# A quantised feed-forward on one core: gate and up rounded through int16, the sigmoid table loaded at another place, five product rows raised by ScalarE

## The chip, the cores and the metric

The program runs on one core of a Trainium2 chip. A time is the device time of one execution in microseconds; a kernel's time is the median of its timed runs. A profile is of one more execution, and its own time stands beside its span, which counts from the first to the last instruction. The engines are TensorE (PE, with its weight loads PEld), VectorE (DVE), ScalarE (ACT), GpSimd (POOL) and SyncE (SP).

## The reference, cut to what matters

Two transformer layers run on x (2048 tokens of 256 channels), each a cross-attention and a feed-forward. The change concerns the last of the four, a gated feed-forward whose activations are rounded to 16-bit steps. Its reference, with the 4-bit weight rounding left out:

```python
def act_qdq(x):
    qmax = 2.0 ** (ACT_BITS - 1) - 1.0
    scale = jnp.maximum(jnp.max(jnp.abs(x)) / qmax, 1e-12)
    return jnp.clip(jnp.round(x / scale), -qmax - 1.0, qmax) * scale
...
x = act_qdq(x)
up = act_qdq(x @ lpbq_dequant(w_up).T)
gate = act_qdq(x @ lpbq_dequant(w_gate).T)
sig = fixed_qdq_u16(jax.nn.sigmoid(gate))
gate = act_qdq(gate * sig)
o = act_qdq(gate * up)
return o @ lpbq_dequant(w_down).T
```

Each `act_qdq` needs the largest magnitude of a whole tensor before one element can be rounded: five times in this stage (x, gate, up, gate times sigmoid, product). Rounded values are whole numbers from -32768 to 32767 times a scale.

## The kernel before, in words

The program runs its stages one after the other; `quantised_ffn` (line 1664) is the last. Each engine has a list of instructions written out in order, and semaphores between them; nothing is reordered. The hidden tensors `gate` and `up` lie as 6 rows (NF) of 128 partitions by 2048 tokens in f32. Its steps:

- VectorE rounds x in `xn`; TensorE turns it in 128x128 pieces into PSUM (line 1716), ScalarE copies it to `xT` (1753).
- TensorE computes 12 rows, v = 0 to 5 of gate and 6 to 11 of up (1732), each into one half of PSUM; ScalarE copies each out (`copy`, 1759), and row v may start when row v - 2 is copied. VectorE takes each gate row's largest magnitude (1848), then `scale_of` (1818) makes the scale: a reduction over rows, GpSimd's reduction over partitions (1707), and a few one-column instructions. Each scale adds one to the semaphore `scaled`; x, gate, up, gated product and output come in this order.
- The gate loop. A number is rounded in f32 by adding 12582912 (MAGIC) and taking it off again. For each gate row ScalarE runs `rounded`: a raise (1766: times the inverse scale, plus MAGIC) and, after waiting for it, a lower (1770: minus MAGIC), both in place; then the sigmoid into one of two `sig` buffers (1790), then the copy of the next up row. VectorE rounds the sigmoid (1864), multiplies by the rounded gate (1865, a scalar_tensor_tensor), and takes the largest magnitude of the up row and of the gated row (1853). The last up row's reduction and the up scale come ahead of the sixth row's step.
- The product phase. ScalarE waits for the up scale and rounds the six up rows with the same two instructions each, then, with the product scale known, raises the gated rows from RAISED = 3 on (1798); VectorE raises rows 0 to 2 (1877). For each row VectorE takes off MAGIC and multiplies by the rounded up (1881), then takes the largest magnitude (1853).
- The output is rounded in four blocks of 512 tokens, rows 0 to 3 on VectorE (1889, 1892) and rows 4 and 5 on ScalarE; TensorE runs 192 matmuls with the down weights (1745); VectorE adds x (1899) and SP stores.

`xn` and `xT` are not read any more once the turned pieces and the twelve rows are done. `res` and the stores take no part in the change.

Of the kernel before, what the change touches and what calls it, by code (L numbers as in the profile page):

```python
# [17 lines left out]

F32 = mybir.dt.float32
BF16 = mybir.dt.bfloat16  # L20
ALU = mybir.AluOpType
ACT = mybir.ActivationFunctionType
AX = mybir.AxisListType
# [2 lines left out]
P = 128  # L26
TOK, D = 2048, 256
# [21 lines left out]
MAGIC = 12582912.0  # L49
# [24 lines left out]
def rstd_steps(nc, dve, own, sqrt_in, sqrt_out, mv, tiles, tmp):  # L74
# [3 lines left out]
    dve.wait_ge(own.sem, own.n)  # L78
    sqrt_in.inc(nc.vector.tensor_scalar(ve, var, EPS, None, ALU.add))
    dve.wait_ge(sqrt_out.sem, sqrt_in.n)  # L80
    own.inc(nc.vector.reciprocal(r, sd))
    dve.wait_ge(own.sem, own.n)
    own.inc(nc.vector.tensor_tensor(t, r, r, ALU.mult))
    dve.wait_ge(own.sem, own.n)
    own.inc(nc.vector.tensor_tensor(w, t, ve, ALU.mult))
    dve.wait_ge(own.sem, own.n)
    own.inc(nc.vector.tensor_scalar(t, w, -0.5, 1.5, ALU.mult, ALU.add))
    dve.wait_ge(own.sem, own.n)
    own.inc(nc.vector.tensor_tensor(w, r, t, ALU.mult))
    dve.wait_ge(own.sem, own.n)  # L90
# [3 lines left out]
def prologue(nc, I, S, mem, sem):  # L94

    ps = mem.ps
    with ExitStack() as ctx:
        def sb(name, shape, dt=F32):
            return ctx.enter_context(nc.sbuf_tensor(name, shape, dt))
# [19 lines left out]
        tmp = sb("p_tmp", [P, 5, TILES])  # L119
        ks = sb("ks", [P, 2, 2, KEYS0], BF16)  # L120
        kc = sb("kc", [P, 3, CTX], BF16)
        kr = sb("kr", [P, BLK])
        vs = sb("vs", [P, 2, ID])
        VC_BUFS = 3
        vc = sb("vc", [P, VC_BUFS, HEADS, 32])
        kbd = sb("kbd", [P, PAIRS, 2, 8], BF16)
        vbd = sb("vbd", [P, PAIRS * (P + 8)])
# [93 lines left out]
        def _(pool):  # L221
# [5 lines left out]
            for ident in (mem.ident, mem.identb):  # L227
                nc.gpsimd.affine_select(out=ident[:], in_=ident[:], compare_op=ALU.not_equal, fill=1.0, base=0,
                                        pattern=[[-1, P]], channel_multiplier=1).then_inc(consts, 1)
# [430 lines left out]
def attention(nc, mem, sem, name, hp, groups, passes, p1_rows, shift, scale, ring, attn, copies, rows, keep, next_loads=None):  # L660
# [87 lines left out]
    with ExitStack() as ctx:  # L748
        def sb(n, shape, dt=F32):
            return ctx.enter_context(nc.sbuf_tensor(f"{name}_{n}", shape, dt))  # L750

        qst = sb("qst", [P, 2, hp, stacks, TOK], BF16)
        kst = sb("kst", [P, 2, hp, stacks, CTX + 3], BF16)
        vst = sb("vst", [P, 2, KCH, P])
        probs = sb("probs", [P, ring, 2, BLK])
        peaks = sb("peaks", [P, hp * TPB, QUARTERS])
        shifts = sb("shifts", [P, hp * TPB], BF16)
        if own_sum:
# [905 lines left out]
def quantised_ffn(nc, mem, sem, out):  # L1664
# [7 lines left out]
    NF = FF2 // P  # L1672
    with ExitStack() as ctx:
        def sb(name, shape, dt=F32):
            return ctx.enter_context(nc.sbuf_tensor(f"f2_{name}", shape, dt))

        def s(n):
            return sem(f"f2_{n}")

        xT = sb("xT", [P, DCH, TOK])  # L1680
        gate, up = sb("gate", [P, NF, TOK]), sb("up", [P, NF, TOK])
        sig = sb("sig", [P, 2, TOK])
        maxes = sb("maxes", [P, 5, NF])
        one, every = sb("one", [P, 5]), sb("every", [P, 5])
        step, inv, k_in = sb("step", [P, 5]), sb("inv", [P, 5]), sb("k_in", [P, 5])
        magic = sb("magic", [P, 2])
        res = sb("res", [P, 2, 2 * D])

        RAISED, ROUNDED = 3, 4
        X, G, U, GG, O = range(5)  # L1690

        own_s, max_ready, max_spread = s("own"), s("max_ready"), s("max_spread")
# [2 lines left out]
        scaled, magic_set, raised = s("scaled"), s("magic_set"), s("raised")  # L1695
        gg_raised = s("gg_raised")
        rg_ready, sig_ready, sig_used, up_ready = s("rg_ready"), s("sig_ready"), s("sig_used"), s("up_ready")
        o_ready_dve, o_ready_act = s("o_ready_dve"), s("o_ready_act")
        out_ready, res_ready = s("out_ready"), s("res_ready")
        stored = [s("stored0"), s("stored1")]  # L1700
        block = ctx.enter_context(nc.Block())

        @block.gpsimd
        def _(pool):
            for n, k in enumerate((X, G, U, GG, O)):
                pool.wait_ge(max_ready, n + 1)
                nc.gpsimd.partition_all_reduce(every[:, k:k + 1], one[:, k:k + 1], P, RMAX).then_inc(max_spread, 1)  # L1707
# [41 lines left out]
        @block.scalar  # L1749
        def _(act):  # L1750
            for u in range(TILES // 2):
                act.wait_ge(x_turned, u + 1)
                nc.scalar.copy(xT[:, :, 2 * P * u:2 * P * (u + 1)],
                               ps[:, u, :].rearrange("p (i c) -> p i c", i=DCH)).then_inc(xT_ready, 1)

            def copy(v):
                act.wait_ge(f_ready, v + 1)
                dst = (gate, up)[v // NF]
                nc.scalar.copy(dst[:, v % NF, :].rearrange("p (b n) -> p b n", b=BLOCKS),  # L1759
                               ps[:, 4 * (v % 2):4 * (v % 2) + 4, :]).then_inc(f_copied, 1)  # L1760

            raises = Tally(raised)

            def raise_by_magic(a, factor):

                raises.inc(nc.scalar.activation(a, a, ACT.Identity, scale=factor, bias=magic[:, 0:1]))  # L1766

            def lower(a, ready):
                act.wait_ge(raised, raises.n)
                nc.scalar.activation(a, a, ACT.Identity, bias=magic[:, 1:2]).then_inc(ready, 1)  # L1770

            def rounded(a, factor, ready):

                raise_by_magic(a, factor)
                lower(a, ready)

            for v in range(NF):
                copy(v)
            act.wait_ge(magic_set, 2)
            for f in range(NF):  # L1780

                if f == 0:
                    act.wait_ge(scaled, 2)
                if f == NF - 1:
                    copy(NF + f)
                rounded(gate[:, f, :], inv[:, G:G + 1], rg_ready)
                act.wait_ge(rg_ready, f + 1)
                if f >= 2:
                    act.wait_ge(sig_used, f - 1)
                nc.scalar.activation(sig[:, f % 2, :], gate[:, f, :], ACT.Sigmoid, scale=step[:, G:G + 1]).then_inc(sig_ready, 1)  # L1790
                if f < NF - 1:
                    copy(NF + f)
            act.wait_ge(scaled, 3)
            for f in range(NF):
                rounded(up[:, f, :], inv[:, U:U + 1], up_ready)
            act.wait_ge(scaled, 4)
            for f in range(RAISED, NF):
                nc.scalar.activation(gate[:, f, :], gate[:, f, :], ACT.Identity, scale=k_in[:, GG:GG + 1], bias=magic[:, 0:1]).then_inc(gg_raised, 1)

            act.wait_ge(scaled, 5)  # L1800
            for q in range(BLOCKS):
                cols = slice(q * BLK, (q + 1) * BLK)
                for f in range(ROUNDED, NF):
                    raise_by_magic(up[:, f, cols], k_in[:, O:O + 1])
                for f in range(ROUNDED, NF):
                    lower(up[:, f, cols], o_ready_act)

        @block.vector
        def _(dve):
            own = Tally(own_s)  # L1810

            def done(ins):
                own.inc(ins)
                dve.wait_ge(own_s, own.n)
# [37 lines left out]
            def largest(k, f, a):  # L1852
                own.inc(nc.vector.tensor_reduce(maxes[:, k, f:f + 1], a[:, f, :], AX.X, ALU.max, apply_absolute_value=True))  # L1853

            for f in range(NF):
                if f == NF - 1:
                    dve.wait_ge(f_copied, 2 * NF)
                    largest(U, f, up)
                    dve.wait_ge(own_s, own.n)
                    scale_of(U, maxes[:, U, :])  # L1860

                dve.wait_ge(sig_ready, f + 1)
                sg, gt = sig[:, f % 2, :], gate[:, f, :]
                done(nc.vector.tensor_scalar(sg, sg, 65535.0 / 65536.0, MAGIC / 65536.0, ALU.min, ALU.add))  # L1864
                nc.vector.scalar_tensor_tensor(gt, sg, MAGIC / 65536.0, gt, ALU.subtract, ALU.mult).then_inc(sig_used, 1)  # L1865
                if f < NF - 1:
                    dve.wait_ge(f_copied, NF + f + 1)
                    largest(U, f, up)
                dve.wait_ge(sig_used, f + 1)
                largest(GG, f, gate)  # L1870
# [3 lines left out]
            for f in range(NF):  # L1874
                ut, gt = up[:, f, :], gate[:, f, :]
                if f < RAISED:
                    done(nc.vector.tensor_scalar(gt, gt, kgg, MAGIC, ALU.mult, ALU.add))
                else:
                    dve.wait_ge(gg_raised, f - RAISED + 1)
                dve.wait_ge(up_ready, f + 1)  # L1880
                done(nc.vector.scalar_tensor_tensor(ut, gt, MAGIC, ut, ALU.subtract, ALU.mult))
                largest(O, f, up)
            dve.wait_ge(own_s, own.n)
            done(nc.vector.tensor_scalar(k_in[:, U:U + 1], step[:, U:U + 1], step[:, GG:GG + 1], None, ALU.mult))
# [133 lines left out]
```

## Time and profile before

| what | us |
|---|---|
| timed runs (3) | 2392.69, 2395.6, 2395.85 |
| their median | 2395.6 |
| profiled execution, its own time | 2390.07 |
| its span | 2388.3 |
| TensorE busy | 2195.6 |
| VectorE busy | 1729.4 |
| ScalarE busy | 1141.7 |
| mean granted TensorE clock | 0.959 of 2.4 GHz |

A row of a timeline gives the start of an instruction or of a run of like ones, its length in us, the engine, the line of the kernel, what it writes and reads, and in brackets the idle time of the engine ahead of it and who ended it. The chain of waits follows the work that ended last back through its releasers. A granted clock of 0.50 is 1.2 GHz, 1.00 is 2.4 GHz.

### The profile page before, as it was taken

How to read it: one execution, taken by the hardware profiler on the slowest of the kernel's cores; microseconds unless marked ns; L12 is line 12 of the kernel's file. 1: busy time of each engine (PE TensorE's matmuls, PEld its weight loads, DVE VectorE, ACT ScalarE, POOL GpSimd, SP SyncE). 2: the span in 40 equal slices, each digit the busy share in tenths (PEclk: the TensorE clock that was granted, in tenths of full speed). 3: DMA queues.
4: the chain of work that ended last, by engine and by line, in shares of the span. 5: the costliest groups of instructions: out<-in, count | busy, mean ns of one | idle time of the engine just before them, and what ended most of it. 6: DMA issues, size and time to landing. Idle time of an engine off the chain costs nothing. (4 is left out here: it accounts for less than half of the span.)

```text
span 2388.3 us, 50931 instructions
## 1 busy us (share of the span) xinstructions
PE 2195.6 (92%) x18996; PEld 1150.5 (48%) x18996; DVE 1729.4 (72%) x3192; ACT 1141.7 (48%) x1305; POOL 652.2 (27%) x353
## 2 busy tenths in 40 slices
PE   7999799999999999999989983999999999999927
PEld 4455344444444444455557651444444444446416
DVE  5635677777777777777734675898988989644494
ACT  1213255545554555555531220577777777822591
POOL 0000355555555555555531212000000000050000
PEclk9999799999999999999999995799999999999968
DMA  6430501111111111110010004500211200010001
GB/s 180 165 119 10 129 11 34 48 33 48 34 48 32 49 34 48 34 47 10 10 49 1 14 14 85 85 12 11 54 26 35 44 7 11 12 45 0 0 0 36
DMA packets 102141, 99.36 MB, mean 42 GB/s; under 512 B 45437, under 2 KB 78563, under 8 KB 101957
## 3 DMA queue, kind: packets, MB, share of 16 engines
q1 hardware_dynamic: 89958, 84.07, 13.9%
q10 hardware_dynamic: 11998, 12.51, 2.4%
q8 instruction: 156, 2.56, 0.5%
q14 instruction: 29, 0.23, 0.0%
HBM read 59.34 MB, written 24.62 MB: 35 GB/s over the span
## 5 line engine op out<-in xcount | busy, mean ns | idle before, releaser
L1055 DVE TENSOR_REDUCE a_peaks<-ps 128x1 f32<-128x400 f32 (+1 forms) x2048 | 1053.5, 568 | 216.3 <-PE ps L935 199.4
L1127 ACT ACTIVATE a_probs<-ps 128x1024 f32<-128x1024 f32 x800 | 795.4, 1022 | 553.2 <-PE ps L974 495.2
L935 PE MATMUL ps<-a_kst,a_qst 96*32 96x401 bf16 (+1 forms) x6144 | 726.0, 347 | 45.6 <-POOL a_outs L852 17.6
L974 PE MATMUL ps<-a_qst,a_kst 97*32 97x512 bf16 (+2 forms) x6336 | 760.5, 382 | 6.8 <-ACT a_probs L1127 2.0
L987 PE MATMUL ps<-a_probs,a_vst 128*64 128x512 f32 (+2 forms) x3328 | 666.7, 593 | 0.6 <-ACT a_probs L1127 0.6
L935 PEld LDWEIGHTS ps<-a_kst,a_qst 96*32 96x32 bf16 (+1 forms) x6144 | 266.1, 101 | 448.0 <-DVE a_peaks L1055 259.0
L974 PEld LDWEIGHTS ps<-a_qst,a_kst 97*32 97x32 bf16 (+2 forms) x6336 | 307.7, 104 | 250.7 <-issue 80.2
L794 POOL TENSOR_TENSOR a_sums<-a_sums,a_probs 128x1024 f32<-128x1024 f32 x128 | 315.5, 2465 | 240.8 <-ACT a_probs L1127 240.8
L987 PEld LDWEIGHTS ps<-a_probs,a_vst 128*64 128x64 f32 (+2 forms) x3328 | 193.0, 123 | 84.4 <-issue 37.2
L837 POOL TENSOR_TENSOR attn<-a_outs,a_recip 128x512 f32 (+1 forms) x16 | 20.5, 1279 | 614.8 <-DMA a_recip<-rows 614.8
L794 DVE TENSOR_TENSOR a_sums<-a_sums,a_probs 128x1024 f32<-128x1024 f32 x128 | 159.7, 1248 | 31.7 <-ACT a_probs L1127 31.7
L1109 ACT CAST a_qst<-ps 1x512 f32 (+1 forms) x128 | 73.8, 577 | 112.2 <-PE ps L944 87.8
L794 POOL TENSOR_TENSOR a_sums<-a_probs 128x1024 f32<-128x1024 f32 x32 | 75.5, 2358 | 175.0 <-PE ps L995 175.0
L1745 PE MATMUL ps<-downT_q,f_up 128*128 128x256 f32 x192 | 43.9, 394 | 54.3 <-DVE f_up L1892 54.3
L792 POOL TENSOR_TENSOR a_sums<-a_sums,a_probs 61x512 f32<-61x512 f32 x64 | 81.0, 1266 | 3.7 <-ACT a_probs L1125 1.1
L837 POOL TENSOR_TENSOR qs_attn<-qs_attn,a_recip 128x512 f32 (+1 forms) x32 | 63.0, 1970 | 45.4 <-DMA a_recip<-rows 45.3
L944 PEld LDWEIGHTS ps<-identb,a_shifts 128*64 128x64 bf16 (+1 forms) x512 | 38.6, 104 | 74.6 <-DVE a_peaks L1055 44.7
L1338 POOL TENSOR_TENSOR f_hT<-f_relu 128x512 f32<-128x512 f32 x32 | 34.5, 1077 | 134.8 <-ACT f_relu L1361 134.8
L1745 PEld LDWEIGHTS ps<-downT_q,f_up 128*128 128x128 f32 x192 | 38.1, 199 | 60.5 <-issue 55.1
L1296 PE MATMUL ps<-f_pjT,f_hT 128*128 128x256 f32 x256 | 56.3, 381 | 7.5 <-POOL f_hT L1338 7.5
L246 POOL MEMSET p_xnT<- 128x512 f32 x4 | 2.1, 524 | 214.2 <-DVE qs_attn L361 214.2
L1262 PE MATMUL ps<-wo,qs_attn 128*128 128x256 f32 x256 | 59.6, 388 | 0.9 <-PEq L748 0.9
(245 smaller groups left out, 1907.7 us busy)
## 6 DMA issues: line engine op xcount, KB each, us to landing
a_qst<-qs_attn SPq DMA_DIRECT2D x44, 256.0 KB
a_recip<-rows SPq DMA_DIRECT2D x64, 128.0 KB, 2.9
a_vst<-values SPq DMA_DIRECT2D x40, 192.0 KB
a_kst<-keys SPq DMA_DIRECT2D x36, 200.0 KB
keys<-ks SPq DMA_DIRECT2D x8, 800.0 KB, 3.4
values<-vs SPq DMA_DIRECT2D x12, 512.0 KB, 2.6
a_qst<-queries SPq DMA_DIRECT2D x18, 256.0 KB
a_recip<-rows SPq DMA_DIRECT2D x64, 64.0 KB, 2.0
```

What stands on the lines that cost most here:

```text
L792: ops.tensor_tensor(sums[a][rows, j, :], sums[a][rows, j, :], probs[rows, c % ring, 0, :], ALU.add).then_inc(sums_added[a], 1)
L794: ops.tensor_tensor(sums[a][:], first if k == 0 else first[:], probs[:, c % ring], ALU.add).then_inc(sums_added[a], 1)
L837: nc.gpsimd.tensor_tensor(attn[:, cols], attn[:, cols] if own_sum else outs[:], recip[:], ALU.mult).then_inc(attn_done, 1)
L935: ins = nc.tensor.matmul(ps[m0:m0 + narrow, bank, 0:PIECE], qst[0:p1_rows, par, j, 0, query:query + narrow], kst[0:p1_rows, par, j, 0, at: ...
L974: ins = nc.tensor.matmul(ps[m0:m1, S_BANKS + 2 * (st % 2) + q, :], kst[0:rows, par, j, stack, c * P + m0:c * P + m1], qst[0:rows, par, j, ...
L987: ins = nc.tensor.matmul(ps[width * j:width * (j + 1), O_BANK, :], vst[0:k, par, c, width * j:width * (j + 1)], probs[0:k, slot, 0 if c == ...
L1055: nc.vector.tensor_reduce(peaks[:, j * TPB + t, quarter:quarter + 1], ps[:, bank, 0:PIECE], AX.X, ALU.max).then_inc(look_reduced, 1)
L1109: nc.scalar.copy(qst[shift:shift + 1, par, j, last_stack, bass.ds(b * BLK, BLK)], ps[shift:shift + 1, bank, :]).then_inc(shifted, 1)
L1127: nc.scalar.activation(probs[0:k, st % ring], ps[0:k, S_BANKS + 2 * (st % 2):S_BANKS + 2 * (st % 2) + 2, :], ACT.Exp, scale=scale).then_in ...
L1262: nc.tensor.matmul(out, mem.attn0[:, p, cols], mem.wo[:, p, :], start=(p == 0), stop=False)
L1296: last = nc.tensor.matmul(ps[:, 6 + k, (t % 2) * D:(t % 2 + 1) * D], hT[:, f, t * P:(t + 1) * P], pjT[:, f, :], start=(f == 0), stop=(f == ...
L1745: last = nc.tensor.matmul(ps[:, u % 8, (t % 2) * D:(t % 2 + 1) * D], up[:, f, t * P:(t + 1) * P], mem.downT[:, f, :], start=(f == 0), stop ...
```

## The change

Three edits in `quantised_ffn`:

- ScalarE rounds a gate row with one Identity activation that multiplies by the inverse scale and writes int16, into one of four row slots (`gate16`, RING = 4) that lie in the memory of `xn`. The sigmoid and VectorE's multiplication read the int16 row. From the fifth row on, the write waits until the row that held its slot has been used. The up rows are rounded in the same way, rows 0 to 3 into `xT`'s memory, rows 4 and 5 into slots 2 and 3 of `gate16`; VectorE's product reads them there.
- A sigmoid of one column into a new tile `table` stands ahead of the gate copies. It is the first Sigmoid of ScalarE's list.
- RAISED goes from 3 to 1: ScalarE raises gated rows 1 to 5, VectorE row 0. ScalarE's order is up rows 0 to 3, raise 1, raise 2, up 4, raise 3, up 5, raise 4, raise 5.

```diff
--- before.py
+++ after.py
@@ -18,6 +18,7 @@
 
 F32 = mybir.dt.float32
 BF16 = mybir.dt.bfloat16
+I16 = mybir.dt.int16
 ALU = mybir.AluOpType
 ACT = mybir.ActivationFunctionType
 AX = mybir.AxisListType
@@ -1680,13 +1681,16 @@
         xT = sb("xT", [P, DCH, TOK])
         gate, up = sb("gate", [P, NF, TOK]), sb("up", [P, NF, TOK])
         sig = sb("sig", [P, 2, TOK])
+        gate16 = mem.xn[:].rearrange("p t d -> p (t d)").bitcast(I16).rearrange("p (f n) -> p f n", n=TOK)
+        up16 = xT[:].rearrange("p i n -> p (i n)").bitcast(I16).rearrange("p (f n) -> p f n", n=TOK)
+        table = sb("table", [P, 1])
         maxes = sb("maxes", [P, 5, NF])
         one, every = sb("one", [P, 5]), sb("every", [P, 5])
         step, inv, k_in = sb("step", [P, 5]), sb("inv", [P, 5]), sb("k_in", [P, 5])
         magic = sb("magic", [P, 2])
         res = sb("res", [P, 2, 2 * D])
 
-        RAISED, ROUNDED = 3, 4
+        RAISED, ROUNDED, RING = 1, 4, 4
         X, G, U, GG, O = range(5)
 
         own_s, max_ready, max_spread = s("own"), s("max_ready"), s("max_spread")
@@ -1698,6 +1702,9 @@
         o_ready_dve, o_ready_act = s("o_ready_dve"), s("o_ready_act")
         out_ready, res_ready = s("out_ready"), s("res_ready")
         stored = [s("stored0"), s("stored1")]
+        def up_whole(f):
+            return up16[:, f, :] if f < RING else gate16[:, f - 2, :]
+
         block = ctx.enter_context(nc.Block())
 
         @block.gpsimd
@@ -1769,33 +1776,43 @@
                 act.wait_ge(raised, raises.n)
                 nc.scalar.activation(a, a, ACT.Identity, bias=magic[:, 1:2]).then_inc(ready, 1)
 
-            def rounded(a, factor, ready):
-
-                raise_by_magic(a, factor)
-                lower(a, ready)
-
+            act.wait_ge(magic_set, 2)
+            raises.inc(nc.scalar.activation(table[:], magic[:, 1:2], ACT.Sigmoid))
             for v in range(NF):
                 copy(v)
-            act.wait_ge(magic_set, 2)
             for f in range(NF):
 
                 if f == 0:
                     act.wait_ge(scaled, 2)
                 if f == NF - 1:
                     copy(NF + f)
-                rounded(gate[:, f, :], inv[:, G:G + 1], rg_ready)
+                if f >= RING:
+                    act.wait_ge(sig_used, f - RING + 1)
+                nc.scalar.activation(gate16[:, f % RING, :], gate[:, f, :], ACT.Identity, scale=inv[:, G:G + 1]).then_inc(rg_ready, 1)
                 act.wait_ge(rg_ready, f + 1)
                 if f >= 2:
                     act.wait_ge(sig_used, f - 1)
-                nc.scalar.activation(sig[:, f % 2, :], gate[:, f, :], ACT.Sigmoid, scale=step[:, G:G + 1]).then_inc(sig_ready, 1)
+                nc.scalar.activation(sig[:, f % 2, :], gate16[:, f % RING, :], ACT.Sigmoid, scale=step[:, G:G + 1]).then_inc(sig_ready, 1)
                 if f < NF - 1:
                     copy(NF + f)
+            def whole_up(f):
+                nc.scalar.activation(up_whole(f), up[:, f, :], ACT.Identity, scale=inv[:, U:U + 1]).then_inc(up_ready, 1)
+
+            def raised_product(f):
+                nc.scalar.activation(gate[:, f, :], gate[:, f, :], ACT.Identity, scale=k_in[:, GG:GG + 1], bias=magic[:, 0:1]).then_inc(gg_raised, 1)
+
             act.wait_ge(scaled, 3)
-            for f in range(NF):
-                rounded(up[:, f, :], inv[:, U:U + 1], up_ready)
+            for f in range(RING):
+                whole_up(f)
+            act.wait_ge(sig_used, RING)
             act.wait_ge(scaled, 4)
-            for f in range(RAISED, NF):
-                nc.scalar.activation(gate[:, f, :], gate[:, f, :], ACT.Identity, scale=k_in[:, GG:GG + 1], bias=magic[:, 0:1]).then_inc(gg_raised, 1)
+            raised_product(1)
+            raised_product(2)
+            whole_up(4)
+            raised_product(3)
+            whole_up(5)
+            raised_product(4)
+            raised_product(5)
 
             act.wait_ge(scaled, 5)
             for q in range(BLOCKS):
@@ -1860,9 +1877,9 @@
                     scale_of(U, maxes[:, U, :])
 
                 dve.wait_ge(sig_ready, f + 1)
-                sg, gt = sig[:, f % 2, :], gate[:, f, :]
+                sg, g16, gt = sig[:, f % 2, :], gate16[:, f % RING, :], gate[:, f, :]
                 done(nc.vector.tensor_scalar(sg, sg, 65535.0 / 65536.0, MAGIC / 65536.0, ALU.min, ALU.add))
-                nc.vector.scalar_tensor_tensor(gt, sg, MAGIC / 65536.0, gt, ALU.subtract, ALU.mult).then_inc(sig_used, 1)
+                nc.vector.scalar_tensor_tensor(gt, sg, MAGIC / 65536.0, g16, ALU.subtract, ALU.mult).then_inc(sig_used, 1)
                 if f < NF - 1:
                     dve.wait_ge(f_copied, NF + f + 1)
                     largest(U, f, up)
@@ -1878,7 +1895,7 @@
                 else:
                     dve.wait_ge(gg_raised, f - RAISED + 1)
                 dve.wait_ge(up_ready, f + 1)
-                done(nc.vector.scalar_tensor_tensor(ut, gt, MAGIC, ut, ALU.subtract, ALU.mult))
+                done(nc.vector.scalar_tensor_tensor(ut, gt, MAGIC, up_whole(f), ALU.subtract, ALU.mult))
                 largest(O, f, up)
             dve.wait_ge(own_s, own.n)
             done(nc.vector.tensor_scalar(k_in[:, U:U + 1], step[:, U:U + 1], step[:, GG:GG + 1], None, ALU.mult))
```

## Rows read from the trace of the kernel before

**Rows 1.** The page, part 1: busy time, share of the span, instructions of each engine.
```profile
PE 2195.6 (92%) x18996; PEld 1150.5 (48%) x18996; DVE 1729.4 (72%) x3192; ACT 1141.7 (48%) x1305; POOL 652.2 (27%) x353
```

**Rows 2.** Busy time by stretch: stretch, length, each engine's busy us, granted TensorE clock.
```profile
2254.40:2296.00 41.60, 29.42 (x67) 11.91 (x65) 41.36 (x21) 40.45 (x21) 0.00 (x0) 0.94 0.00 1
2304.50:2338.70 34.20, 0.00 (x0) 0.00 (x0) 32.04 (x21) 22.58 (x12) 0.35 (x1) 0.50 0.00 0
2341.00:2346.00 5.00, 4.99 (x13) 4.06 (x14) 4.96 (x14) 4.93 (x9) 0.00 (x0) 0.56 0.00 0
2351.00:2388.30 37.30, 33.87 (x157) 29.56 (x156) 5.95 (x9) 0.00 (x0) 0.00 (x0) 1.00 0.17 57
```

**Rows 3.** Chain of waits from the gate's scale on: start, us, engine and line.
```profile
2246.89 2.10 ACT f_gate L1766
...
2249.01 2.00 ACT f_gate L1770
...
2251.03 1.28 ACT L1790
...
2252.33 2.01 ACT f_sig L1790
...
2254.44 1.24 DVE f_sig L1864
...
2255.70 2.29 DVE f_gate L1865
...
2263.55 2.29 DVE f_gate L1865
```

**Rows 4.** Timeline of VectorE, product phase: start, us, instruction, [idle before it, releaser].
```profile
2304.46 1.29 DVE L1877 TENSOR_SCALAR f_gate<-f_gate,f_k_in 128x2048 f32<-128x2048 f32 x1
2305.78 2.29 DVE L1881 SCALAR_TENSOR_TENSOR f_up<-f_gate,f_up 128x2048 f32<-128x2048 f32 x1
...
2310.31 1.28 DVE L1877 TENSOR_SCALAR f_gate<-f_gate,f_k_in 128x2048 f32<-128x2048 f32 x1
...
2323.28 2.29 DVE L1881 SCALAR_TENSOR_TENSOR f_up<-f_gate,f_up 128x2048 f32<-128x2048 f32 x1 [1.20 <-ACT f_gate L1798]
...
2332.33 2.28 DVE L1881 SCALAR_TENSOR_TENSOR f_up<-f_gate,f_up 128x2048 f32<-128x2048 f32 x1
```

**Rows 5.** Timeline of TensorE, up rows and the last matmuls.
```profile
2241.39 13.90 PE L1732 MATMUL ps<-f_xT,upT 128*128 128x512 f32 x32
2256.14 7.13 PE L1732 MATMUL ps<-f_xT,upT 128*128 128x512 f32 x16 [0.86 <-ACT f_up L1759]
...
2341.01 43.86 PE L1745 MATMUL ps<-downT_q,f_up 128*128 128x256 f32 x192 [54.30 <-DVE f_up L1892]
```

**Rows 6.** ScalarE's groups by line and form: busy us, mean ns of one, idle before.
```profile
L1610 ACT ACTIVATE f_hT<-ps,b 128x512 f32<-128x512 f32 x16 | 11.0, 686 | 41.5 <-PE ps L1565 41.5
...
L1380 ACT ACTIVATE f_qc<-ps,f_bq 128x512 bf16<-128x512 f32 x8 | 5.5, 687 | 14.8 <-PE ps L1308 14.8
...
L1601 ACT ACTIVATE f_tmp<-f_tmp 128x4 f32<-128x4 f32 x4 | 0.8, 205 | 33.8 <-DVE f_tmp L79 33.8
```

**Rows 7.** VectorE's groups by line and form: two scalar_tensor_tensors of 128x512.
```profile
L1455 DVE SCALAR_TENSOR_TENSOR f_qr<-ps,f_bq,f_qc 128x512 f32<-128x512 f32 x8 | 6.0, 751 | 10.1 <-ACT f_qc L1380 10.0
L1899 DVE SCALAR_TENSOR_TENSOR f_res<-ps,f_step,x_sb 128x512 f32<-128x512 f32 x8 | 6.0, 751 | 28.7 <-PE ps L1745 28.7
```

**Rows 8.** Timeline of ScalarE: xT copies, first gate copy, first up copy, up rows, raises.
```profile
2203.38 1.08 ACT L1753 COPY f_xT<-ps 128x512 f32<-128x512 f32 x2 [1.52 <-PE ps L1716]
2207.25 1.86 ACT L1759 COPY f_gate<-ps 128x2048 f32<-128x2048 f32 x1 [2.80 <-PE ps L1732]
...
2254.24 1.85 ACT L1759 COPY f_up<-ps 128x2048 f32<-128x2048 f32 x1
...
2297.03 2.10 ACT L1766 ACTIVATE f_up<-f_up,f_magic,f_inv 128x2048 f32<-128x2048 f32 x1 [1.86 <-DVE f_inv L1830]
...
2321.17 6.05 ACT L1798 ACTIVATE f_gate<-f_gate,f_magic,f_k_in 128x2048 f32<-128x2048 f32 x3
```

## Prediction

> **What bounds the kernel now.** First the page's busy shares: over the whole span TensorE is busy 92%, VectorE 72%, ScalarE 48% [rows 1]. That average belongs to the attention stages; the change touches only the quantised feed-forward, the last 196 us. So second, the busy times by stretch of that tail [rows 2]. From 2254.4 to 2296 (gate rounding and sigmoid) VectorE is busy 41.36 of 41.60 us, ScalarE 40.45, TensorE 29.42. From 2304.5 to 2338.7 (products) VectorE has 32.04 of 34.20, ScalarE 22.58, TensorE nothing. From 2351 only TensorE works. Third, the chain of waits [rows 3]: the gate's factor is known, ScalarE runs raise, lower, table load and sigmoid one after the other from 2246.89 to 2254.34, and the chain then passes to VectorE, which keeps it through six rounds of 7.85 us (2255.70 to 2263.55). Fourth, the product phase on VectorE's timeline [rows 4]: 5.85 us for a row that it raises itself (2304.46 to 2310.31), 4.525 for one that ScalarE raised ((2332.33 - 2323.28) / 2), with one stop of 1.20 us at 2323.28 for ScalarE's first raised row. So the path is: ScalarE for 7.45 us, then VectorE to the last scale, then TensorE, 192 matmuls in 43.86 us [rows 5].
>
> **Part 1: gate rounded in one instruction, and the table load.** On the path stand, for gate row 0: raise 2.10, lower 2.00, load 1.28, sigmoid 2.01, starts at 2246.89, 2249.01, 2251.03, 2252.33 [rows 3]. After: one ACTIVATE with one per-partition operand, then the sigmoid. The lower and the sigmoid each have one such operand and take 2.00, the raise has two and takes 2.10 [rows 3], so I put the int16 write at 2.00. Sigmoid start: 2246.89 + 2.00 + 0.02 (gap as before) = 2248.91 in place of 2252.33: **3.42 us earlier** (0.10 for the operand, 2.02 for the lower, 1.30 for the load).
>
> What a write or read of int16 costs no row shows. Nearest for ScalarE's write: 128x512 from PSUM with a bias operand takes 687 ns into bf16 and 686 into f32 [rows 6]. Nearest for VectorE's read: its scalar_tensor_tensor of line 1455, whose second tensor is the bf16 tile f_qc, takes 751 ns, that of line 1899 with only f32 takes 751 [rows 7]. ScalarE has no row that reads 16-bit data from SBUF; I give the sigmoid its 2.00. So two bytes cost nothing and gain nothing: 2.00 on ScalarE, and no change of the 2.29 on VectorE. The far ends are 1.85, the plain copy of the same row [rows 8], and 4.11, the pair that is replaced; the first would add 0.15 us to the gain, the second is rival A.
>
> The load moves behind the eight xT copies. ScalarE is free from 2203.38 + 1.08 = 2204.46 to 2207.25, 2.80 us, waiting for TensorE's first gate row [rows 8]. Load 1.28 plus an ACTIVATE on one column (205 ns for 128x4 [rows 6]) is 1.5 us: hidden with 1.3 to spare. If that cover were gone it would push only the first gate copy, behind which ScalarE is idle again until the next gate row. No later load is to be expected: before, the identities and copies behind the load needed none. In the row, ScalarE's next instruction starts 1.30 us after the load [rows 3], so 1.30 is what I take. The Trainium skill (ScalarE: Activation LUTs, What ACT_TABLE_LOAD costs) prices a switch at about 2.66 us, a load of 1283 ns and a drain of 1380; by it the sum below would be 1.36 larger, but the trace agrees only with the first part, and no drain stands beside it here.
>
> **Does the gate loop follow 3.42 earlier?** Yes, if nothing else becomes late. VectorE needs 7.85 per row. ScalarE needs 2.00 + 2.00 + 1.85 = 5.85, TensorE 13.90 / 2 = 6.95 per up row [rows 5]. Due times: VectorE starts at 2254.44 - 3.42 = 2251.02 and wants up row 0 at 2254.6; its copy starts behind the sigmoid at 2250.8 and ends at 2252.7 (TensorE finishes that row near 2248.4, halfway through its 13.90). Sigmoid row 1 is done near 2256.6 and wanted at 2258.9; from then ScalarE gains 2 us a row until it is paced by TensorE, whose last up row ends at 2255.29 + 4 x 6.95 = 2283.1; copied by 2285.0, wanted at 2251.02 + 5 x 7.85 = 2290.3. The new wait for a free int16 slot (sig_used of four rows back) is met long before. So the up scale is known 3.42 earlier, ScalarE starts its up rows at 2297.03 - 3.42 = 2293.61 [rows 8], and VectorE starts the products at 2304.46 - 3.42 = 2301.04 [rows 4].
>
> **Part 2: up in one instruction, two more rows raised by ScalarE.** ScalarE has four up rows first, 4 x 2.00 at most: until 2301.6. Behind these stand the wait for the product scale (2301.04, met) and the raises: three take 6.05 [rows 8], 2.02 each, so row 1 is raised by 2303.7, row 2 by 2305.7, up row 4 rounded by 2307.7, row 3 raised by 2309.7, and the last by 2315.8. VectorE raises row 0 itself: 2301.04 + 5.85 = 2306.89, and wants row 1 there (3.2 us of slack), rows 2 to 5 at 4.525 distance: 2311.4, 2315.9, 2320.5, 2324.99; the slack grows to over 9. So the last product starts at 2324.99 where it started at 2332.33: **7.34 us earlier**. Of it 3.42 come from part 1, 2 x 1.325 = 2.65 from two raises that leave VectorE, and the rest, 1.27, is the stop at 2323.28 that ends (1.20 idle and the overlap that an unheld instruction has).
>
> **After that** nothing changes: the output scale, the rounding by blocks, the matmuls. TensorE restarts at half its clock: granted 0.56 over 2341 to 2346 [rows 2], so 4.4 us at 1.2 GHz (0.5 x 4.4 + 0.6 = 2.8 of 5.0), before 2.4 GHz. It stood idle 54.30 us [rows 5] and will for some 51, so I expect the same; bounded from both sides, that stretch could vanish (2.2 us gained) or double (2.2 lost). Instruction counts on the other queues, SP's, POOL's and the DMAs, do not change.
>
> **Sum.** 7.34 us off the profiled execution (2390.07, of which 2388.3 is the span): 2382.7. The three timed runs lie higher, median 2395.6, so the time is forecast as 2395.6 - 7.3 = **2388.3**.
>
> **Rivals.**
> A, int16 costs ScalarE double, 4.00 to write. For: no row shows it. Against: bf16 writes cost the same as f32 [rows 6]. Start gain 1.4; the gate loop is then 4.00 + 2.00 + 1.85 = 7.85, level with VectorE. Four up rows last from 2295.6 to 2311.6, row 1 is raised at 2313.7 and wanted at 2308.9; from there VectorE needs row 5 at about 2332.3, as before. No change: 2395.6.
> B, slower: VectorE reads the int16 tensor at half rate in its scalar_tensor_tensors, six for gate and six for up, all on its path. At 2 x 2.29 that is 12 x 2.29 = 27.5 lost against 7.3 won: 2415.8. It decides from 7.34 / 12 = 0.61 us each. For: no VectorE row with an integer operand. Against: rows 7.
> C, ScalarE becomes the end of the product phase, so that the two moved rows bring nothing. Gain 3.42 + 1.27 = 4.7: 2390.9. For: a raise costs 2.02 there against 1.325 on VectorE. Against: 3.2 us of slack at the tightest row; row 5 would have to come 9 us late. The Trainium skill's rule (ScalarE: Activation LUTs, Rules for kernel authors) speaks against the move too: multiplications and additions belong on VectorE, not ScalarE. The trace agrees with it on the price of one, not on which engine sets the end here.
> D, the change doesn't do what it says: a table load is put ahead of the first gate sigmoid all the same. Gain 7.34 - 1.30 = 6.0: 2389.6. Against: with the set already active nothing calls for one.
>
> **Chances and range.** Forecast 0.74, A 0.08, B 0.05, C 0.05, D 0.04, something unseen 0.04. The runs of before spread over 3.2 us, and the clock's stretch adds up to 2.2 either way, so the forecast's own range is 2384.5 to 2391.5; with D and C inside and A and B left out, 2384 to 2392.5. A measurement of this kernel can tell about 0.2%, 4.8 us, from no change: faster means under 2390.8. Of the forecast 0.70 lies there, with D and half of C 0.76; same takes A, the rest of the forecast and of C, 0.18; slower is B and a little unseen, 0.06.
>
> **What would show it.** A table load between 2204.5 and 2207.3, none at the gate; rounding writes of 2.00 (part 1; 4 means A); VectorE's first sigmoid row 3.4 us after ScalarE's start less than before; its scalar_tensor_tensors still 2.29 (else B); rows 1 to 5 of the product at 4.5 us distance without idle (else C); the last matmul group still 43.9. The forecast is wrong if VectorE shows idle time between 2251 and 2325 beyond the waits for scales.

## The result and the profile after

The changed kernel was timed at 2383.35 us, the median of 5 runs from 2381.33 to 2385.58, with the kernel before at 2392.82 beside it: ratio 0.9956, 95% interval 0.9941 to 0.997, so it is faster, by some 0.4%. The forecast was 2388.3 with a range from 2384.0 to 2392.5: the sign was right, the range missed the median by 0.65 us, and 9.5 us came off where 7.3 were forecast. The sections below show that the part of the trace that the change touches became shorter by just the 7.34 us of the sum; what missed is above all the time that the sum was subtracted from.

ScalarE's timeline in the changed kernel (start, us, line, what it writes and reads), beside [rows 3, 8]:

```profile
2203.83 1.07 ACT L1760 COPY f_xT<-ps 128x512 f32<-128x512 f32 x2 [1.52 <-PE ps L1723]
2204.92 1.28 ACT L1780 ACT_TABLE_LOAD   x1
2206.22 0.20 ACT L1780 ACTIVATE f_table<-f_magic 128x1 f32<-128x1 f32 x1
2207.70 1.86 ACT L1766 COPY f_gate<-ps 128x2048 f32<-128x2048 f32 x1 [1.28 <-PE ps L1739]
...
2247.28 2.00 ACT L1791 ACTIVATE xn<-f_gate,f_inv 128x2048 int16<-128x2048 f32 x1 [3.38 <-DVE f_inv L1847]
2249.31 2.00 ACT L1795 ACTIVATE f_sig<-xn,f_step 128x2048 f32<-128x2048 int16 x1
...
2294.01 7.68 ACT L1799 ACTIVATE f_xT<-f_up,f_inv 128x2048 int16<-128x2048 f32 x4 [4.97 <-DVE f_inv L1847]
2301.60 4.06 ACT L1802 ACTIVATE f_gate<-f_gate,f_magic,f_k_in 128x2048 f32<-128x2048 f32 x2
2305.57 1.99 ACT L1799 ACTIVATE xn<-f_up,f_inv 128x2048 int16<-128x2048 f32 x1
```

The load stands at 2204.92, between the last xT copy and the first gate copy, and ScalarE still waits 1.28 us for TensorE behind it. A rounding that writes int16 takes 2.00, the sigmoid that reads int16 takes 2.00. Four up rows take 7.68 in place of four pairs of 2.1 and 2.0.

VectorE's timeline of the same kernel, beside [rows 3, 4]:

```profile
2251.42 1.23 DVE L1881 TENSOR_SCALAR f_sig<-f_sig 128x2048 f32<-128x2048 f32 x1 [4.18 <-ACT f_sig L1795]
2252.69 2.29 DVE L1882 SCALAR_TENSOR_TENSOR f_gate<-f_sig,xn 128x2048 f32<-128x2048 f32 x1
...
2260.53 2.29 DVE L1882 SCALAR_TENSOR_TENSOR f_gate<-f_sig,xn 128x2048 f32<-128x2048 f32 x1
...
2301.44 1.29 DVE L1894 TENSOR_SCALAR f_gate<-f_gate,f_k_in 128x2048 f32<-128x2048 f32 x1
2302.76 2.29 DVE L1898 SCALAR_TENSOR_TENSOR f_up<-f_gate,f_xT 128x2048 f32<-128x2048 f32 x1
...
2307.29 2.28 DVE L1898 SCALAR_TENSOR_TENSOR f_up<-f_gate,f_xT 128x2048 f32<-128x2048 f32 x1
...
2311.81 2.28 DVE L1898 SCALAR_TENSOR_TENSOR f_up<-f_gate,f_xT 128x2048 f32<-128x2048 f32 x1
...
2325.37 2.28 DVE L1898 SCALAR_TENSOR_TENSOR f_up<-f_gate,xn 128x2048 f32<-128x2048 f32 x1
```

The first sigmoid row starts 4.14 us after ScalarE's first rounding (2247.28 to 2251.42), in place of 7.55 (2246.89 to 2254.44). The loop runs at 7.84 as before (2252.69 to 2260.53), and the multiplication with an int16 operand takes 2.29. One product row is raised by VectorE, then five products follow at 4.52 us each, with no idle time between them.

TensorE's timeline and its granted clock by stretch, beside [rows 2, 5]:

```profile
2241.84 41.36 PE L1739 MATMUL ps<-f_xT,upT 128*128 128x512 f32 x96
2334.06 44.07 PE L1752 MATMUL ps<-downT_q,f_up 128*128 128x256 f32 x192 [50.86 <-DVE f_up L1909]
```

```profile
2334.00:2339.00 5.00, 4.94 (x12) 3.94 (x13) 4.97 (x14) 4.93 (x9) 0.00 (x0) 0.51 0.00 0
2339.00:2344.00 5.00, 5.00 (x25) 4.41 (x24) 4.93 (x15) 3.97 (x6) 0.00 (x0) 1.00 0.00 0
```

The last group starts at 2334.06 in place of 2341.01 and takes 44.07 in place of 43.86: it again begins at half clock, 0.51 over its first five us. Counted from ScalarE's first gate rounding, where the change begins to act, the group starts 86.78 us later (2334.06 - 2247.28); before it was 94.12 (2341.01 - 2246.89). That is 7.34 us. All runs below are read by this distance, which I call the stage; what lies ahead of it, up to the first gate rounding, is the lead.

### The profile page after: what moved, and what is told of

It is laid out like the page before. It is cut to its first block and busy times, and to the rows that moved or that the text cites. A ratio compares the mean times of both kernels' runs of the same rounds, so it can differ in the third digit from the quotient of the medians.

```text
span 2381.5 us, 50920 instructions
## 1 busy us (share of the span) xinstructions
PE 2194.6 (92%) x18996; PEld 1147.2 (48%) x18996; DVE 1727.0 (73%) x3190; ACT 1121.1 (47%) x1296; POOL 652.9 (27%) x353
## 5 line engine op out<-in xcount | busy, mean ns | idle before, releaser
L838 POOL TENSOR_TENSOR qs_attn<-qs_attn,a_recip 128x512 f32 (+1 forms) x32 | 63.7, 1991 | 43.9 <-DMA a_recip<-rows 43.9
```

The source lines that it names most:

```text
L838: nc.gpsimd.tensor_tensor(attn[:, cols], attn[:, cols] if own_sum else outs[:], recip[:], ALU.mult).then_inc(attn_done, 1)
```

## The experiments

**The kernel before, once more.** No edit.

> The kernel before, unchanged. Two theories of why the change was timed 9.5 us shorter where its own stage is 7.35 us shorter in the traces. T1, spread between executions: from the gate's scale on, the stage lasts 141.4 us in every profile (2246.9 to 2388.3), the timed runs of this kernel spread over some 3 us, and their median falls anywhere from 2391 to 2396. T2, the change also shortens what lies ahead of the stage: then this kernel's runs sit at 2393 to 2396 each time, and the lead up to the gate's scale is longer by 2 us here than in the changed kernel's executions.

Median 2392.19 over 12 runs from 2387.94 to 2396.45, with 29 more runs of the same program beside them: 2388.03 to 2397.6, median 2392.83; ratio 0.9998 (0.9988 to 1.0008). Seven of the twelve runs lie below 2393, which T2 excludes. The first gate rounding and the last group, from the timelines of ScalarE and TensorE:

```profile
2250.98 2.09 ACT L1766 ACTIVATE f_gate<-f_gate,f_magic,f_inv 128x2048 f32<-128x2048 f32 x1 [3.44 <-DVE f_inv L1830]
...
2345.10 43.92 PE L1745 MATMUL ps<-downT_q,f_up 128*128 128x256 f32 x192 [54.29 <-DVE f_up L1892]
```

The stage in its trace is 2345.10 - 2250.98 = 94.12 us, as before to the hundredth, while the span is 2392.4 in place of 2388.3. So the stage repeats and the lead does not. The spread goes with the granted clock: of the 29 runs the 6 with a mean clock of 0.960 or more average 2388.7 us, the 9 at 0.959 2391.8, the 9 at 0.958 2394.4, the 5 at 0.957 2395.6. Among the twelve the order is looser: the eight at 0.959 lie anywhere from 2388.15 to 2394.76.

**Only the early table load.**

```diff
+            act.wait_ge(magic_set, 2)
+            raises.inc(nc.scalar.activation(table[:], magic[:, 1:2], ACT.Sigmoid))
             for v in range(NF):
                 copy(v)
-            act.wait_ge(magic_set, 2)
```

> Only the early sigmoid of one column. By my sum: no table load between lower and sigmoid, everything from there on 1.30 us earlier (the load's 1.28 and one gap), the stage from the gate's scale to the end 140.1 instead of 141.4. Rivals: 2.66 earlier if a drain went with the load, 0 if a load stays at the gate.

ScalarE's timeline of this kernel at the gate:

```profile
2212.00 1.28 ACT L1779 ACT_TABLE_LOAD   x1
...
2254.36 2.09 ACT L1767 ACTIVATE f_gate<-f_gate,f_magic,f_inv 128x2048 f32<-128x2048 f32 x1 [3.38 <-DVE f_inv L1832]
2256.48 2.00 ACT L1771 ACTIVATE f_gate<-f_gate,f_magic 128x2048 f32<-128x2048 f32 x1
2258.52 2.00 ACT L1792 ACTIVATE f_sig<-f_gate,f_step 128x2048 f32<-128x2048 f32 x1
```

No load stands between the lower and the sigmoid, and the sigmoid starts 0.04 us behind the lower. TensorE's last group in the same trace:

```profile
2347.20 44.59 PE L1746 MATMUL ps<-downT_q,f_up 128*128 128x256 f32 x192 [54.29 <-DVE f_up L1894]
```

The stage is 2347.20 - 2254.36 = 92.84 us: 1.28 less, where 1.30 was expected. To the end of the span only 0.57 are left (140.84 after 141.41), because the last group took 44.59. The Trainium skill (ScalarE: Activation LUTs, What ACT_TABLE_LOAD costs) counts a drain of 1380 ns with a load of 1283; by that, an estimate from the page, the stage would have become 2.66 shorter, and the trace agrees with the load alone, 1.28. The timed runs cannot show so little: ratio 0.9997 (0.9987 to 1.0008). This profile drew the longest lead of all, and its clock is the lowest. The spans and mean granted clocks of the changed kernel's first profile and of this one:

```profile
core 0: 2381.5 us, clock 0.960
```

```profile
core 0: 2395.2 us, clock 0.955
```

**Only the int16 rounding.** The changed kernel without the early sigmoid, with RAISED = 3. ScalarE keeps the new order behind the fourth up row: up 4, raise 3, up 5, raises 4 and 5.

```diff
-        RAISED, ROUNDED, RING = 1, 4, 4
+        RAISED, ROUNDED, RING = 3, 4, 4
...
-            raises.inc(nc.scalar.activation(table[:], magic[:, 1:2], ACT.Sigmoid))
...
-            raised_product(1)
-            raised_product(2)
             whole_up(4)
```

> Only the int16 rounding of gate and up, rows 3 to 5 raised by ScalarE as before, the table load at its old place. By my sum: VectorE's first sigmoid row 2.12 us earlier (2.02 for the lower, 0.10 for the operand), and the stop of 1.27 us ahead of product row 3 gone, since ScalarE raises that row near 2306 after the gate's scale at 2246.9, wanted near 2319.9: 3.4 us in all, stage 138.0. Rival: 2.1 only, if the stop stays.

The first gate rounding and the last group, from the timelines of ScalarE and TensorE:

```profile
2248.82 2.00 ACT L1790 ACTIVATE xn<-f_gate,f_inv 128x2048 int16<-128x2048 f32 x1 [3.37 <-DVE f_inv L1844]
...
2339.52 43.86 PE L1752 MATMUL ps<-downT_q,f_up 128*128 128x256 f32 x192 [54.77 <-DVE f_up L1906]
```

The stage is 2339.52 - 2248.82 = 90.70: 3.42 less, as the sum has it; median 2389.03, ratio 0.9984 (0.9975 to 0.9993). VectorE's timeline at the place where it stopped for 1.20 us in [rows 4]:

```profile
2317.26 2.29 DVE L1895 SCALAR_TENSOR_TENSOR f_up<-f_gate,f_xT 128x2048 f32<-128x2048 f32 x1
2319.59 2.29 DVE L1867 TENSOR_REDUCE f_maxes<-f_up 128x1 f32<-128x2048 f32 x1
2321.80 2.28 DVE L1895 SCALAR_TENSOR_TENSOR f_up<-f_gate,f_xT 128x2048 f32<-128x2048 f32 x1
```

The product of row 3 follows the largest magnitude of row 2 at once, so that stop is gone by the rounding alone.

**Only the two moved rows.**

```diff
-        RAISED, ROUNDED = 3, 4
+        RAISED, ROUNDED = 1, 4
```

> Only RAISED = 1, all rounding in two instructions as before. If moving the two raises were a gain by itself: 2.65 us shorter. By my reading the ScalarE queue then ends the product phase (rival C of the prediction): six up rows are rounded until 2321.2, row 1 is raised at 2323.25 where VectorE wants it at 2310.3, and the rest follows at 4.525: last product at 2341.4 instead of 2332.3, 9.1 us longer, stage 150.5.

Slower: 2400.58, ratio 1.004 (1.0025 to 1.0055). VectorE's timeline in the product phase:

```profile
2306.41 2.29 DVE L1881 SCALAR_TENSOR_TENSOR f_up<-f_gate,f_up 128x2048 f32<-128x2048 f32 x1
2308.74 2.29 DVE L1853 TENSOR_REDUCE f_maxes<-f_up 128x1 f32<-128x2048 f32 x1
2323.91 2.29 DVE L1881 SCALAR_TENSOR_TENSOR f_up<-f_gate,f_up 128x2048 f32<-128x2048 f32 x1 [12.88 <-ACT f_gate L1798]
...
2341.99 2.28 DVE L1881 SCALAR_TENSOR_TENSOR f_up<-f_gate,f_up 128x2048 f32<-128x2048 f32 x1
```

VectorE stands idle for 12.88 us ahead of row 1, released by ScalarE's raise. The ends of the stage, from the timelines of ScalarE and TensorE:

```profile
2247.53 2.09 ACT L1766 ACTIVATE f_gate<-f_gate,f_magic,f_inv 128x2048 f32<-128x2048 f32 x1 [3.44 <-DVE f_inv L1830]
...
2350.68 44.48 PE L1745 MATMUL ps<-downT_q,f_up 128*128 128x256 f32 x192 [63.32 <-DVE f_up L1892]
```

The stage is 2350.68 - 2247.53 = 103.15, 9.03 longer. This is the prediction's rival C, in a kernel where it decides: with twelve rounding instructions ahead of the raises, ScalarE ends the phase. Two things differ here from the changed kernel, the price of a rounding and ScalarE's order, and no run with five rows raised by ScalarE has one of them without the other. An estimate for the order: behind four up rows instead of six, each 4.02 us, row 1 would have been raised 8.04 us earlier, and VectorE would still have waited 12.88 - 8.04 = 4.84 us.

**The changed kernel with RAISED = 3.** VectorE raises rows 1 and 2 again.

```diff
-        RAISED, ROUNDED, RING = 1, 4, 4
+        RAISED, ROUNDED, RING = 3, 4, 4
...
-            raised_product(1)
-            raised_product(2)
```

> The changed kernel with RAISED = 3, so that VectorE raises rows 0 to 2 as before; the rest of the change stays. By my sum 2.65 us come back: from the gate's scale to the last matmul group's start 87.0 + 2.65 = 89.65 us. If the two moved rows brought nothing (rival C): 87.0. Against that stands what the same edit did by itself, 9.03 us longer.

```profile
2248.52 2.00 ACT L1791 ACTIVATE xn<-f_gate,f_inv 128x2048 int16<-128x2048 f32 x1 [3.38 <-DVE f_inv L1845]
...
2337.95 44.28 PE L1752 MATMUL ps<-downT_q,f_up 128*128 128x256 f32 x192 [53.51 <-DVE f_up L1907]
```

In these rows of ScalarE's and TensorE's timelines the group starts at 2337.95, 89.43 us after the first gate rounding (2248.52): 2.65 more than with RAISED = 1. So handing rows 1 and 2 to ScalarE is worth 2.65 us with the int16 rounding and the new order, and costs 9.03 without them. The three parts add up in that order: 1.28 + 3.42 + 2.65 = 7.35, against 7.34 for the whole. The Trainium skill's rule that multiplications and additions belong on VectorE (ScalarE: Activation LUTs, Rules for kernel authors) would have kept the two rows there; the trace agrees with it where ScalarE sets the end of the phase, and not where VectorE does.

**The changed kernel, once more.** No edit.

> The changed kernel, unchanged. T1 (the 9.5 us of the first timing were 7.35 of the stage and a draw from the spread of the lead): over more runs the median lies near 2392.8 - 7.35 = 2385.5, the runs spread over 2381 to 2391 as those of the kernel before spread over 2388 to 2397.6, and the stage from the gate's scale to the last matmul group's start is again 87.0 us, whatever the span. T2 (the change shortens the lead as well): the median stays at 2383.4 or below and no run comes above 2386.

Median 2386.93 over 8 runs from 2381.43 to 2389.51, ratio 0.9969 (0.9955 to 0.9983). The first gate rounding, TensorE's last group, and the span with its clock:

```profile
2252.98 2.00 ACT L1791 ACTIVATE xn<-f_gate,f_inv 128x2048 int16<-128x2048 f32 x1 [3.38 <-DVE f_inv L1847]
...
2339.76 44.22 PE L1752 MATMUL ps<-downT_q,f_up 128*128 128x256 f32 x192 [50.86 <-DVE f_up L1909]
```

```profile
core 0: 2387.4 us, clock 0.957
```

The stage is 2339.76 - 2252.98 = 86.78, as in the first profile, in a span 5.9 us longer. Five of the eight runs lie above 2386, which T2 excludes. Over all 13 runs of the changed kernel the median is 2384.72 and the mean 2385.0; over the 57 runs of the kernel before that stood beside these experiments the mean is 2392.9. The difference of means, 8.0, has the stage's 7.34 well within its uncertainty, and the ratio of this timing (0.9969 is 7.4 us) meets it.

**More matmuls ahead of the last group, 32.** They read weights, write a PSUM bank that is not in use, and nothing reads them.

```diff
             pe.wait_ge(f_copied, 2 * NF)
+            pe.wait_ge(gg_raised, NF - RAISED)
+            for k in range(32):
+                nc.tensor.matmul(ps[:, 7, :], mem.gateT[:, k % 2, 0:P], mem.upT[:, k % 2, 0:BLK], start=(k % 2 == 0), stop=(k % 2 == 1))
```

> The changed kernel with 32 more matmuls of 512 columns on TensorE, into a PSUM bank not in use, after the last raise and ahead of the output's matmuls; their results are not read. If the half clock at the restart is what lengthens the last group, it starts at 2.4 GHz and its 192 matmuls take near 41.5 us in place of 44.07: 2.5 us less on the span, the median near 2383. If the group waits for rounded rows instead, its length stays at 43.9 to 44.6 and the time at 2385.5.

```profile
2321.24 30.72 PE L1745 MATMUL ps<-upT,gateT 128*128 128x512 f32 x64 [32.35 <-ACT f_gate L1805]
2351.80 41.60 PE L1755 MATMUL ps<-downT_q,f_up 128*128 128x256 f32 x192
```

TensorE's timeline shows a shorter group, 41.60. That does not yet tell the clock from the wait for rounded rows, as the group starts so late here that VectorE and ScalarE have rounded them all (VectorE's last rounding ends at 2349.8); the next experiment does. And 32 matmuls in f32 run as 64 instructions and take 30.72 us, and hold the group until 2351.80. Median 2395.59, ratio 1.0006 (0.9995 to 1.0017): the late start took the gain on the group and the 7.3 us of the change together.

**The same with 16.** `range(16)` in place of `range(32)`.

> As e6_warm with 16 extra matmuls in place of 32. There 32 of them ran as 64 instructions for 30.72 us and held the last group until 2351.8, 12 us after it could have started; the group itself took 41.60. Sixteen take 30.72 - 32 x 0.43 = 17.0 us from the last raise, against 18.5 us to the last group's start without them, so they end in time, and the idle time before the group stays under 2 us. By the clock reading the group takes 41.6 again, the stage from the gate's scale to the end 132.0 in place of 134.5 us, the median 2.5 us under the changed kernel's (2384.7 over 13 runs): 2382.2, 0.44% under the kernel before. Rivals: the idle rest throws the clock back and the group takes 44 (2384.7); or the extra matmuls still end late and the group starts late by as much (2386 and above).

```profile
2248.20 2.00 ACT L1794 ACTIVATE xn<-f_gate,f_inv 128x2048 int16<-128x2048 f32 x1 [3.37 <-DVE f_inv L1850]
...
2316.45 17.04 PE L1745 MATMUL ps<-upT,gateT 128*128 128x512 f32 x32 [32.33 <-ACT f_gate L1805]
2334.87 41.71 PE L1755 MATMUL ps<-downT_q,f_up 128*128 128x256 f32 x192 [1.38 <-DVE f_up L1912]
```

```profile
2335.00:2340.00 5.00, 5.00 (x24) 4.42 (x25) 4.96 (x15) 4.93 (x8) 0.00 (x0) 1.00 0.00 0
2340.00:2345.00 5.00, 5.00 (x25) 4.42 (x24) 4.93 (x15) 3.88 (x6) 0.00 (x0) 1.00 0.00 0
```

The extra matmuls end 1.38 us before the group, which runs at full clock from its start (1.00 in both stretches) and takes 41.71, while VectorE and ScalarE round beside it (4.96 and 4.93 us busy of the first five). So the half clock, and not the rounded rows, had lengthened the group. From the first gate rounding to the span's end it is 131.8 us (2380.0 - 2248.20), against 134.22 and 134.42 in the two profiles of the changed kernel. Median 2382.74, ratio 0.9957 to the kernel before (0.9944 to 0.9971). The traces put it some 2.5 us under the changed kernel; its timed runs, 2380.66 to 2386.99, overlap with those of the changed kernel (2381.33 to 2389.51), so by these alone the two are not told apart.

## Why the prediction was right and where it was wrong

- **Part 1, 3.42 us.** Met: VectorE's first sigmoid row came 3.41 us earlier against ScalarE's start (4.14 and 7.55). An int16 write or read cost nothing in any of its three places, 2.00 on ScalarE for both and 2.29 on VectorE, so the choice of the nearest row, a bf16 one, held for integers. Rivals A and B fell with these rows.
- **The hidden load.** Met: 1.28 us of the cover were left where 1.3 was worked out, and rival D fell.
- **The loop 3.42 earlier.** Met: 7.84 us a row, VectorE never waited for ScalarE behind the first row.
- **Part 2, 7.34 in all.** Met: 94.12 became 86.78. Row 1 was raised by 2303.64 (the first of two in 4.06 from 2301.60, at 2.03 each) and wanted at 2307.29, so ScalarE had some 3.6 us to spare; 3.2 was worked out. Rival C did not come about here, and the experiment with RAISED alone shows how near it stood: the int16 rounding and the new order buy the slack together. By the rows above, an estimate: with all six up rows ahead of the raises, row 1 would have been raised 2 x 1.9 us later, at 2307.4, just when VectorE wants it.
- **The last group.** Said to stay at 43.9 with up to 2.2 us either way; it took 44.07 and 44.22, and 41.71 where TensorE was kept busy ahead of it. The bound of 2.2 us for a stretch that vanishes came out at 2.36 and 2.51.
- **The base, wrong.** The step that failed is the one from the sum to a time: "2395.6 - 7.3 = 2388.3", with a spread of 3.2 us from three runs. The measured median lies 4.95 us under it. Of these 2.78 are the base: the five runs of the kernel before that stood beside the result have their median at 2392.82. Over 29 runs the kernel before has its median at 2392.83 and spreads over 9.6 us. By the same sum the forecast would have been 2392.8 - 7.3 = 2385.5, and the changed kernel's median over 13 runs is 2384.72. The rest, 2.2 us down to 2383.35, fits a draw of five runs from such a spread, and the second median of the changed kernel, 2386.93, lies 1.4 on the other side of 2385.5; no run shows more than that. The profile had a warning that was not used: its own execution at 2390.07 lay below all three timed runs by 2.6 us or more. That the sum taken off it, 2382.7, comes within 0.65 of the measured median is luck in part, with medians that come out at 2383.35 and 2386.93.

What the spread of the lead consists of no run here varied, but the traces show where much of it arises. Between the shortest and the longest lead (kernel before, and the early table load alone, 7.47 us apart) 3.9 us have come about at the first score matmul of the first attention (247.74 and 251.65), 7.1 at a row of the first feed-forward (1390.79 and 1397.88), and 7.4 where the last feed-forward's weights are turned (2183.48 and 2190.84): it arises in the first 1400 us. TensorE's busy time and granted clock from 160 to 180 us, in the kernel before and with the early table load alone:

```profile
160.00:180.00 20.00, 20.00 (x88) 13.56 (x87) 3.72 (x6) 3.19 (x6) 0.00 (x0) 0.83 0.00 1
```

```profile
160.00:180.00 20.00, 20.00 (x79) 15.04 (x79) 2.76 (x4) 1.94 (x4) 0.00 (x0) 0.66 0.00 1
```

TensorE is busy without a pause in both, with 64 matmul instructions of four columns among the work, and its clock falls to 1.2 GHz there (granted 0.54 and 0.50 from 170 to 175); in the second trace it stays down for longer, (0.83 - 0.66) x 20 = 3.4 us of work at full clock. Each of the ten profiles has one of these two values, six 0.83 and four 0.66, and the two profiles of the changed kernel have one of each. So this part of the spread comes ahead of the change and with it alike. Why the clock stays down for longer in some executions, and what makes up the rest of the 7.5 us, stays open.

## What to carry to other kernels

Work out due times for every engine in the stage, not the instruction that goes: the same two moved rows were worth 2.65 us where ScalarE had some 3.6 us of slack and cost 9.03 where it had none, so which of the two is seen depends on what was changed before. Read a small change by a distance inside the trace, from where it begins to act to where it ends: 94.12 and 86.78 repeated to the hundredth while whole executions of one kernel spread over 10 us. Take the base of a forecast from as many executions as there are, the profiled one among them, and give the range the spread that these have.

## What the runs showed of the hardware

- ScalarE writes int16 from f32 and reads it at the rate of f32, 2.00 us for 128x2048, rounding included; VectorE's scalar_tensor_tensor with one int16 tensor takes 2.29, as with f32.
- After 32 to 63 us without work TensorE came back at 1.2 GHz each time. The last group's 192 instructions took 43.86 to 44.59 us after 50.86 to 63.32 us without work, and 41.60 and 41.71 with work up to 1.38 us ahead of them.
- TensorE's clock also fell while it was busy: over 160 to 180 us it was busy all 20, and the granted clock was 0.83 in six profiles and 0.66 in four, at the same place of the program.
- A matmul of f32 shows as two instructions, of 0.43 us each for 512 columns at full clock: 64 took 30.72 us and 32 took 17.04, both from a start at half clock, and (30.72 - 17.04) / 32 = 0.43. The last group's 192 are such instructions, for 96 matmuls of the kernel.
